# AdaLN block: the opening modulation by pairs of columns instead of in one sum over all rows

### Which function is being tuned?

```python
mod = (_silu(c) @ wmod).reshape(4, 6, 1, 1024)          # c (4, 1024), wmod (1024, 6 * 1024)
sa, ca, ga, sb, cb, gb = (mod[:, i] for i in range(6))
ga, gb = (2 * (g >= 0) - 1) * maximum(abs(g), 0.25) for g in (ga, gb)
h = layernorm(x) * (1 + ca) + sa                        # x (4, 512, 1024) float32
x = x + ga * attention(h, wq, wk, wv, wo)               # 32 heads of 128, 8 kv heads, rope, window 256
h = layernorm(x) * (1 + cb) + sb
x = x + gb * moe(h)                                     # gate, top 2 of 8 experts of rank 64
```

### What does the change do?

The first 2048 columns of `wmod` are rearranged on the host, so that transfers 2q and 2q + 1 together hold all 1024 rows of the 512 columns that chunks 2q and 2q + 1 of the norm need (256 of `sa`, 256 of `ca`). A strip of 32 partitions now holds the products of two blocks of 128 rows, so the strips have to be added: VectorE does it with a reduction behind each turn. The opening becomes four rounds, one for each pair of chunks; the products of a pair are issued one round later, around the next pair's turn. The first wmod transfer waits for the second tile of x, the w_q chunks are loaded between the wmod pairs, and VectorE makes the high part of the first one as well. The number of wmod transfers, their size and the products are the same.

```diff
--- before.py
+++ after.py
@@ -111,11 +111,12 @@
 
         s_wm = [sem(f"s_wm{i}") for i in range(4)]
         s_c0 = sem("s_c0"); s_sig = sem("s_sig"); s_sil = sem("s_sil"); s_ct = sem("s_ct"); s_ctc = sem("s_ctc")
-        s_mm0 = sem("s_mm0"); s_mr0 = sem("s_mr0"); s_mt0 = sem("s_mt0"); s_mod0 = sem("s_mod0")
+        s_mm0 = sem("s_mm0"); s_mr0 = sem("s_mr0"); s_mt0 = sem("s_mt0"); s_sum = sem("s_sum"); s_mod0 = sem("s_mod0")
         s_wp = [sem(f"s_wp{i}") for i in range(4)]
         s_mm1 = sem("s_mm1"); s_mr1 = sem("s_mr1"); s_mt1 = sem("s_mt1"); s_mod1 = sem("s_mod1")
         s_gt = sem("s_gt"); s_gs = sem("s_gs"); s_md = [sem("s_md0"), sem("s_md1")]
-        LNB = [5, 6, 3, 4, 7, 2]
+        LNB = [3, 4, 5]
+        SLICES = [2, 7]
         LATE = (2, 5, 3, 4)
         LATE_BANK = [7, 5, 5, 5]
         def late_source(i):
@@ -140,16 +141,16 @@
             eng.dma_start(c_in[:], c.rearrange("b (k p) -> (b k) p", p=P)).then_inc(s_c0, 16)
             eng.dma_start(ident_t[:], ident).then_inc(s_id, 16)
             load_chunk(eng, 0, 5, 0)
-            for k in range(KT):
-                if k >= 4:
-                    eng.wait_ge(s_mm0, k - 3)
-                eng.dma_start(wm[k % 4][:], wmod[k * P:(k + 1) * P, 0:2 * D]).then_inc(s_wm[k % 4], 16)
-            for j in (0, 1):
-                first_load(eng, j)
+            eng.wait_ge(s_xb[1], 16)
+            for i in range(KT):
+                if i >= 4:
+                    eng.wait_ge(s_mm0, i - 3)
+                eng.dma_start(wm[i % 4][:], wmod[i * P:(i + 1) * P, 0:2 * D]).then_inc(s_wm[i % 4], 16)
+                if i % 2 == 1:
+                    first_load(eng, i // 2)
             for t, src in ((cos_t, cos), (sin_t, sin), (mask_t, mask)):
                 eng.dma_start(t[:], src).then_inc(s_cst, 16)
-            for j in (2, 3, 4):
-                first_load(eng, j)
+            first_load(eng, 4)
             for i in range(KT):
                 gate_slice(eng, i)
                 for j in {3: (5, 6), 7: (7, 8, 9)}.get(i, ()):
@@ -161,11 +162,14 @@
             eng.activation(c_sig[:], c_in[:], ACT.Exp, scale=-1.0).then_inc(s_sig, 1)
             first_chunk(eng, False)
             act_ln_sqrt(eng, 0)
-            eng.wait_ge(s_mm0, KT)
-            eng.activation(swapped[0][:], bank[2][:], ACT.Copy).then_inc(s_mr0, 1)
-            act_chunk(eng, 0, 0)
-            for k in range(KT):
-                act_ln_chunk(eng, 0, k, LNB[k % 6])
+            for q in range(4):
+                eng.wait_ge(s_mm0, 2 * q + 2)
+                if q >= 2:
+                    eng.wait_ge(s_mt0, q - 1)
+                eng.activation(swapped[q % 2][:], bank[SLICES[q % 2]][:], ACT.Copy).then_inc(s_mr0, 1)
+                eng.wait_ge(s_mod0, 2 * q + 2)
+                for k in (2 * q, 2 * q + 1):
+                    act_ln_chunk(eng, k, LNB[k % 3])
             eng.wait_ge(s_hi, 5)
             act_chunk(eng, 0, 4)
             act_rope(eng, 0, 0, True)
@@ -218,21 +222,21 @@
             eng.tensor_copy(cT[:, :, 0:BATCH], bank[1][:, 0:KT * BATCH].rearrange("p (b k) -> p k b", b=BATCH)).then_inc(s_ctc, 1)
             dve_ln_stats(eng, 0, 1, lambda t: None)
             dve_ln_normalise(eng, 0)
-            eng.wait_ge(s_mt0, 1)
-            src = bank[1][:].rearrange("p (c j q) -> p j c q", c=4, j=4)
-            for s in range(2):
-                for j in range(2):
-                    dst = modT[0][:, :, s, 4 * j:4 * j + 4].rearrange("p b c -> p c b")
-                    eng.tensor_scalar(dst, src[:, 2 * s + j, :, 0:BATCH], float(s), None, ALU.add).then_inc(s_mod0, 1)
-            eng.wait_ge(s_mod0, 4)
-            dve_ln_mod(eng, 0)
-            eng.wait_ge(s_split, 2)
-            dve_first_lo(eng, 0)
-            for k in range(KT):
-                dve_ln_chunk(eng, 0, k)
-                if k in (0, 2, 4):
-                    dve_first_hi(eng, 1 + k // 2)
-                    dve_first_lo(eng, 1 + k // 2)
+            for q in range(4):
+                dve_first_hi(eng, q)
+                eng.wait_ge(s_mt0, q + 1)
+                eng.tensor_reduce(sums[:], bank[6][:].rearrange("p (c j b) -> p c b j", c=4, j=4)[:, :, 0:BATCH, :],
+                                  mybir.AxisListType.X, ALU.add).then_inc(s_sum, 1)
+                eng.wait_ge(s_sum, q + 1)
+                for s in range(2):
+                    dst = modT[0][:, :, s, 2 * q:2 * q + 2].rearrange("p b c -> p c b")
+                    eng.tensor_scalar(dst, sums[:, 2 * s:2 * s + 2, :], float(s), None, ALU.add).then_inc(s_mod0, 1)
+                if q == 0:
+                    eng.wait_ge(s_split, 2)
+                dve_first_lo(eng, q)
+                for k in (2 * q, 2 * q + 1):
+                    dve_ln_chunk(eng, 0, k)
+            eng.wait_ge(s_mod0, 8)
             dve_first_lo(eng, 4)
             eng.wait_ge(s_cst, 48)
             for r in range(1 + GQ):
@@ -266,38 +270,57 @@
                 m = eng.transpose(bank[6][:, cc * P:(cc + 1) * P], row[:, cc * P:(cc + 1) * P], ident_t[:])
             m.then_inc(s_mt1, 1)
 
+        def pe_open_row(eng, i):
+
+            q, z = divmod(i, 2)
+            if z == 0 and q >= 2:
+                eng.wait_ge(s_mr0, q - 1)
+            eng.wait_ge(s_wm[i % 4], 16 * (i // 4 + 1))
+            for j in range(4):
+                m = eng.matmul(bank[SLICES[q % 2]][32 * j:32 * j + 32, :], cT[:, 4 * z + j, :], wm[i % 4][:, j * 512:(j + 1) * 512],
+                               start=z == 0, stop=z == 1)
+            m.then_inc(s_mm0, 1)
+
+        def pe_open_turn(eng, q):
+
+            if q:
+                eng.wait_ge(s_sum, q)
+            eng.wait_ge(s_mr0, q + 1)
+            for cc in range(4):
+                m = eng.transpose(bank[6][:, cc * P:(cc + 1) * P], swapped[q % 2][:, cc * P:(cc + 1) * P], ident_t[:])
+            m.then_inc(s_mt0, 1)
+
+        def pe_open_chunk(eng, k):
+
+            eng.wait_ge(s_h, k + 1)
+            if k == 0:
+                eng.wait_ge(s_split, 2)
+            if k % 2 == 0:
+                eng.wait_ge(s_split, 3 + k // 2)
+            mk = mm3(eng, bank[0][:], sl(w_k, lambda t: t[:, k, :]), sl(hT, lambda t: t[:, k, :]), k == 0, k == KT - 1)
+            if k == KT - 1:
+                mk.then_inc(s_proj, 1)
+            mq = mm3(eng, bank[1][:], sl(w_q, lambda t: t[:, k, 0:HD]), sl(hT, lambda t: t[:, k, :]), k == 0, k == KT - 1)
+            if k == KT - 1:
+                mq.then_inc(s_proj, 1)
+
         def p0_pe(eng):
             eng.wait_ge(s_id, 16)
             eng.wait_ge(s_sil, 4)
             eng.transpose(bank[1][:, 0:KT * BATCH], c_in[:], ident_t[0:KT * BATCH, 0:KT * BATCH]).then_inc(s_ct, 1)
             eng.wait_ge(s_ctc, 1)
-            for k in range(KT):
-                eng.wait_ge(s_wm[k % 4], 16 * (k // 4 + 1))
-                for j in range(4):
-                    m = eng.matmul(bank[2][32 * j:32 * j + 32, :], cT[:, k, :], wm[k % 4][:, j * 512:(j + 1) * 512],
-                                   start=k == 0, stop=k == KT - 1)
-                m.then_inc(s_mm0, 1)
-                if k in (5, 6):
-                    pe_ln_chunk(eng, 0, k - 5, LNB[k - 5], 6)
-            eng.wait_ge(s_mr0, 1)
-            for cc in range(4):
-                m = eng.transpose(bank[1][:, cc * P:(cc + 1) * P], swapped[0][:, cc * P:(cc + 1) * P], ident_t[:])
-            m.then_inc(s_mt0, 1)
-            for k in range(2, 6):
-                pe_ln_chunk(eng, 0, k, LNB[k], 6)
-            eng.wait_ge(s_mod0, 4)
-            eng.wait_ge(s_split, 2)
-            for k in range(KT):
-                eng.wait_ge(s_h, k + 1)
-                if k + 6 < KT:
-                    pe_ln_chunk(eng, 0, k + 6, LNB[k], 6)
-                if k % 2 == 0:
-                    eng.wait_ge(s_split, 3 + k // 2)
-                mk = mm3(eng, bank[0][:], sl(w_k, lambda t: t[:, k, :]), sl(hT, lambda t: t[:, k, :]), k == 0, k == KT - 1)
-                if k == KT - 1:
-                    mk.then_inc(s_proj, 1)
-                mq = mm3(eng, bank[1][:], sl(w_q, lambda t: t[:, k, 0:HD]), sl(hT, lambda t: t[:, k, :]), k == 0, k == KT - 1)
-            mq.then_inc(s_proj, 1)
+            for q in range(4):
+                pe_open_row(eng, 2 * q)
+                pe_open_row(eng, 2 * q + 1)
+                if q:
+                    pe_open_chunk(eng, 2 * q - 2)
+                pe_open_turn(eng, q)
+                for k in (2 * q, 2 * q + 1):
+                    pe_ln_chunk(eng, 0, k, LNB[k % 3], 3)
+                if q:
+                    pe_open_chunk(eng, 2 * q - 1)
+            for k in (KT - 2, KT - 1):
+                pe_open_chunk(eng, k)
             for i in range(4):
                 pe_gate_slice(eng, i)
             for h in range(1, GQ):
@@ -339,6 +362,7 @@
             mrow = sb(a, "mrow", [P, 256])
             mabs = sb(a, "mabs", [P, 256])
             msgn = sb(a, "msgn", [P, 256])
+            sums = sb(a, "sums", [P, 4, BATCH])
         prob = sb(p1, "prob", [P, GQ, 3 * P])
```

(20 more changed lines are left out.)

### Where does the old version spend its time?

One profiled execution on the slowest core, in us unless ns is written; L12 is line 12 of the kernel. 1 busy time (PEld: TensorE's weight loads), 2 busy tenths in 40 slices (PEclk: granted clock), 3 DMA queues, 4 the chain that ended last, 5 costly groups with the idle time before them and its releaser, 6 DMA issues.

```text
span 2617.1 us, 40239 instructions
## 1 busy us (share of the span) xinstructions
PE 2586.8 (99%) x12873; PEld 2152.1 (82%) x12873; DVE 1585.6 (61%) x4192; ACT 1157.8 (44%) x2579; POOL 156.4 (6%) x82
## 2 busy tenths in 40 slices
PE   7999999999999999999999999999999999999999
PEld 4888888888888888888888888888888888887887
DVE  5676776666666665556666565556566655546543
ACT  4566665553445443333445443333444443335441
POOL 0211122220000000000000000000000000000122
PEclk9999999999999999999999999999999999999999
DMA  8766676649534454347444454347454556546221
GB/s 324 267 218 247 242 265 241 232 162 350 183 137 172 176 185 147 116 148 271 170 147 158 179 182 161 120 146 272 177 202 173 202 195 223 184 171 258 97 81 57
DMA packets 156312, 499.78 MB, mean 191 GB/s; under 512 B 15088, under 2 KB 39984, under 8 KB 154672
## 3 DMA queue, kind: packets, MB, share of 16 engines
q1 hardware_dynamic: 151744, 482.23, 50.3%
q10 hardware_dynamic: 4464, 16.25, 1.6%
HBM read 376.76 MB, written 121.67 MB: 190 GB/s over the span
## 4 chain that ended last, share of the span: by engine, by line
PE 86%; issue 10%; POOL 1%; DMA 1%; DVE 1%; ACT 1%; SPq 0%; DVEq 0%; POOLq 0%; ACTq 0%
PE bank L675 26%; PE bank L677 26%; PE bank L676 26%; PE bank L740 4%; POOL w_q_lo L631 1%; DMA wm<-in_wmod 1%; PE bank L1677 1%; PE bank L251 0%; PE bank L768 0%; POOL w_v_lo L631 0%; PE bank L696 0%; PE bank L1718 0%; PE bank L1690 0%; PE bank L1691 0%; DMA stage<-in_wk 0%
## 5 line engine op out<-in xcount | busy, mean ns | idle before, releaser
L675 PE MATMUL bank<-w_o_hi,qo_hi 128*128 128x512 f32 x1024 | 411.3, 402 | 0.8 <-DVE acc L1129 0.7
L675 PE MATMUL bank<-hT_hi,w_q_hi 128*128 128x512 f32 x1024 | 400.6, 391 | 0.3 <-DVE swapped L1106 0.2
L677 PE MATMUL bank<-w_o_hi,qo_lo 128*128 128x512 f32 x1024 | 400.2, 391 | 0.0
L676 PE MATMUL bank<-w_o_lo,qo_hi 128*128 128x512 f32 x1024 | 399.0, 390 | 0.0
L676 PE MATMUL bank<-hT_lo,w_q_hi 128*128 128x512 f32 x1024 | 398.6, 389 | 0.0
L677 PE MATMUL bank<-hT_hi,w_q_lo 128*128 128x512 f32 x1024 | 398.5, 389 | 0.0
L915 ACT ACTIVATE prob<-prob,nbias 128x384 f32<-128x384 f32 (+2 forms) x512 | 273.5, 534 | 124.3 <-DVE nbias L1142 113.2
L1142 DVE CUSTOM_DVE_ANT_0 prob<-bank,mask_t 128x384 f32<-128x384 f32 (+2 forms) x512 | 232.5, 455 | 138.6 <-PE bank L677 78.0
L1009 ACT ACTIVATE pT_hi<-bank 128x384 fp32r<-128x384 f32 (+2 forms) x512 | 205.9, 409 | 243.5 <-PE bank L740 239.2
L1105 DVE TENSOR_TENSOR rotated<-bank,cos_t 128x512 f32<-128x512 f32 x160 | 110.6, 692 | 292.5 <-ACT swapped L898 290.2
L1172 DVE TENSOR_TENSOR pT_lo<-bank,pT_hi 128x384 fp32r<-128x384 f32 (+2 forms) x512 | 229.7, 449 | 91.2 <-ACT pT_hi L1009 77.1
(11 more groups left out here) (211 smaller groups left out, 4543.0 us busy)
## 6 DMA issues: line engine op xcount, KB each, us to landing
w_q_hi<-w_q_hi_scratch SPq DMA_DIRECT2D x96, 512.0 KB, 8.3
w_q_lo<-w_q_lo_scratch SPq DMA_DIRECT2D x96, 512.0 KB, 8.9
w_o_hi<-w_o_hi_scratch SPq DMA_DIRECT2D x96, 512.0 KB, 7.7
w_o_lo<-w_o_lo_scratch SPq DMA_DIRECT2D x96, 512.0 KB, 8.4
stage<-in_wq SPq DMA_DIRECT2D x32, 512.0 KB, 5.9
stage<-in_wo SPq DMA_DIRECT2D x32, 512.0 KB, 5.2
w_q_hi_scratch<-w_q_hi SPq DMA_DIRECT2D x32, 512.0 KB, 6.4
w_q_lo_scratch<-w_q_lo SPq DMA_DIRECT2D x32, 512.0 KB, 7.0
```

Source lines behind the costliest of these rows:

```text
L675: eng.matmul(o, st[0], mv_[0], start=start, stop=False)
L676: eng.matmul(o, st[0], mv_[1], start=False, stop=False)
L677: return eng.matmul(o, st[1], mv_[0], start=False, stop=stop)
```

### How long did it take before?

| | us |
|---|---|
| median of 3 runs | 2620.82 (2619.69 to 2621.32) |
| profiled execution, its own time | 2618.85 |
| its span | 2617.1 |
| TensorE busy | 2586.8 (99% of the span) |
| VectorE busy | 1585.6 (61%) |
| ScalarE busy | 1157.8 (44%) |

### What was expected?

It took TensorE's queue to bound the opening stage: 22.5 plus 16.2 us gives 38.7, then 4.2 and 2.8 give about 45.7 instead of 48.25, 2.5 us sooner. Predicted 2618.4 us, range 2615.3 to 2622.0.

### What happened to the run time?

Run time stayed within half a per cent, down by 0.2%.

The changed kernel takes 2615.29 us (median of 17 runs, 2613.67 to 2616.98) against 2620.39 us before (17 runs, 2619.02 to 2622.11). The ratio is 0.998, 95% interval 0.9974 to 0.9987. That is 5.1 us less. The profiled execution has a span of 2611.9 us against 2617.1.

The account below looks back on a forecast made before the run.

Parts of the forecast that it names:

- the work moves and none disappears: Opening stage: the change moves work under the wmod transfers, removes none, and adds three modulation turns, three copies and small VectorE operations.
- the last block lands later by the w_q bytes: Last wmod block: three w_q chunks ahead of it (1.57 MB, 3.7 us) make it land at about 33.6 instead of 29.9.
- TensorE has no gaps behind the stage: Behind the opening stage: TensorE is without gaps, so the 2.5 us gain should reach the kernel's end.
- 43.6 us by the transfers: End of the opening stage: the last wmod block's landing at about 33.6 alone would let it end near 43.6.
- 45.7 by TensorE's queue: End of the opening stage: TensorE has little slack, so its queued work ends at about 45.7 instead of 48.25.
- The sum for TensorE: TensorE's opening queue: from 22.5, 16.2 us of work to 38.7, then 4.2 and 2.8 us, ending at about 45.7.
- Its start: Start of TensorE's queue sum: the fourth wmod block is there at 22.5 as before.
- The price of transposes: TensorE's work ahead of the last turn: four transposes cost 0.66 us; two turns 1.3, four norm chunks 2.6.
- The tail: Behind the last turn's start: 4.2 us to the first product behind it, then two chunks, 2.8 us.
- the hold as a loss: First wmod transfer: the load held back until x's second tile has landed could eat the gain; no separate size given.
- The slower side: Products between 20 and 31 us: half of 16.2 us at 1.2 GHz adds 8 us, 2626 us; slower by over 0.2%: 0.05.

### Why was the prediction wrong in its size, and right in its direction?

**The main cause.** The opening got shorter because the matrix products of K and the first Q head, which used to start only when all of wmod had landed and been summed, now run beside the wmod transfers. Behind the start of the last wmod row the stage took 18.3 us before and takes 8.9 now. With the products put back behind the last block and all else as changed it took 17.0. So the products account for 8.2 of the 9.5 us, and the earlier norm and the modulation in pairs for 1.3. About 3 of the 8.2 are a lower clock of TensorE that came with the products' absence, by an estimate from a run with spare products in their place. The saving is paid for with a last row that starts 4.6 us later (34.47 instead of 29.91), as three chunks of w_q come ahead of it. The rest, 4.9 us, is the gain, and it reaches the end whole (spans 2617.1 and 2611.9). With the products put back, the kernel took 2623.64 us and the gain was gone.

**What held.** That the work moves and none disappears; that the last block lands later by the w_q bytes (3.7 us forecast, 4.56 measured; 0.1 of the rest is a first row that starts later, 12.68 instead of 12.55 us, and 0.7 was not traced); that TensorE has no gaps behind the stage, so that the gain arrives undiminished.

**The step that failed: which limit ends the stage.** The prediction had two ends, 43.6 us by the transfers and 45.7 by TensorE's queue, and took the later. The stage ended at 43.33. Put ahead of the last pair, 1 MB more of transfers moved the last row by 2.58 us and the end by 2.61: the transfers set it. That the end by the transfers, 43.6, lies so near 43.33 is in part luck: it took the last row to start 0.9 us too early and what stands behind it to last 10.0 us, without a sum for it, where 8.9 was measured. The sum for TensorE was 2.4 us too long, in three terms. The rows of the trace before that they rest on:

```profile
19.96 1.60 PE L277 MATMUL bank<-wm,cT 128*32 128x512 f32 x8 [0.56 <-DMA wm<-in_wmod]
22.45 1.07 PE L277 MATMUL bank<-wm,cT 128*32 128x512 f32 x8 [0.89 <-DMA wm<-in_wmod]
...
37.81 0.66 PE L839 MATMUL bank<-ident_t,xb 128*128 128x128 f32 x4 [0.25 <-DVE hT_lo L1235]
38.22 0.47 PE L675 MATMUL bank<-hT_hi,w_k_hi 128*128 128x512 f32 x1
```

- Its start. It said that the fourth wmod block "is there at 22.5 as before". In the trace before, the fourth block's row began at 19.96, and 22.45 was the fifth's. With one w_q chunk ahead it is 21.2; measured 21.33. 1.2 us.
- The price of transposes. A group of four has a duration of 0.66 us, but the next instruction starts sooner, after 0.41 in the trace before (37.81 to 38.22). In the changed kernel four take 0.44 from start to next start and eight 0.79. The work ahead of the last turn was priced at 16.2 us and took 15.1, with 0.5 of waiting: rows 5.0 (not 5.4), chunks 7.6 (not 6.9), turns 0.9 (not 1.3), transposes 1.6 (not 2.6). 0.6 us.
- The tail. From the last turn to the first product of its pair took 4.2 us before and 3.4 now: before, a group of transposes stood between the chunk's split and the product (1.33 us from the split's start to the product, now 0.74), and the modulation was copied once more (0.17 us) ahead of ScalarE. Two chunks took 2.97 and not 2.8. 0.6 us together.

**How near the other limit is.** Without the hold on the first wmod transfer the norm of x ended 2.1 us later, and so did the stage (45.47), through TensorE's queue alone, no wmod transfer in the chain. Part of the delay is TensorE's rate: the transposes and two wmod rows behind the late norm ran at about half of it (the rows took 3.57 us, and 1.85 a round later), the first products began 2.9 us late, and 0.8 of that was made up. What the late norm alone costs was not separated. A round takes TensorE about 6.2 us, and so do its 2.6 MB of transfers. The prediction feared the hold as a loss; it is worth 2.1 us of the 4.9, as x's last tiles come ahead of wmod. With the products of a pair in their own round instead of one later, TensorE stood for 2.7 us in each of four rounds, and the kernel took 2626.32 us: without that lag the change would have been a loss.

**The slower side.** The prediction feared that the products would run at the low clock that the trace showed between 20 and 31 us (0.88 and 0.81). They ran at 1.00 instead. Between 20 and 31 us that is not their doing alone: with all products behind the last block the clock was 1.00 in this stretch as well. From 31 us on they keep it up: with them beside the transfers it is 1.00 up to 47 us, and with the products last it is 0.89 from 31 to 36 us and 0.74 from 36 to 47. The Trainium skill, TensorE: Matmul & The Clock Gate, section "What's actually happening", has the same direction: the throttled state is the default, and activity releases it. The traces agree for this pair of kernels: the clock was lower where the products had been taken out.

### What carries over to other kernels?

When work is moved under transfers, write both queues down block by block, each block's landing with its own row, and see which one is later at the last block; a landing read one block off was half of the error here. Price short instructions from where they stand back to back, not from a lone group. And where a round of compute is as long as a round of transfers, look at what starts the first round: a delay there is hardly made up (here 2.1 of 2.9 us were left at the end).

### What did the runs show of the hardware that was not expected?

- Leaving TensorE idle beside the transfers can cost again afterwards. With the products last it was busy 2.85 and 2.65 of 5 us ahead of 31 and of 36 us, the granted clock was 0.74 in the next 11, and products came 0.43 us apart instead of 0.23. With spare products in the gaps (clock 1.00), turn, transposes and 48 products took 12.2 us instead of 14.6. It did not happen each time: with 1 MB more of transfers ahead of the last pair TensorE was busy 5.00 and then 2.98 of the same 5 us, and the clock stayed at 1.00. The Trainium skill, TensorE: Matmul & The Clock Gate, section "Wait — 56ns, not 53.3ns?", has 426.7 ns between starts for 512 columns at 1.2 GHz, and 215.7 at 2.4 GHz. The first agrees with the 0.43; these fp32r products came 0.23 us apart at the upper level, a little more than the second.
- The granted clock of a stretch does not tell all: the first wmod row took 1.93 us and later ones 1.06 for the same eight matmuls, with 1.00 shown in both stretches. Without the hold on the first wmod transfer sixteen such matmuls took 3.57 us at 21.7 us and 1.85 a round later, again with 1.00 in both.
- wmod blocks of 1 MB, several in the queue, kept 415 to 426 GB/s from 12 to 31 us with three engines working beside them.
